# Tile assignment moved into attention's batches, row weights written right behind the slots, and a tail in which VectorE adds all result rows

## The edit

The assignment is cut in two. Its first part makes the counts (r_counted), for which TensorE now waits; the rest is spread over VectorE's work between the shared MLP and the second batch of attention, and r_start comes at its end. SyncE issues the weights of two tiles ahead of the pads and those of three behind. The row weights of groups 0, 1 and 2 are written right behind the group's slots, and ScalarE's step for group 2 moves up. In the tail VectorE adds both results of all batches, and batch 7 is finished and stored in halves; the last product of the shared MLP goes to two banks for that. Left out of the diff are declarations, and in two places blank lines.

```diff
...
 WARM = 80
-LEAN_AT = {5: 1, 11: 2, 16: 3, 22: 4}
+LEAN_AT = {5: 1, 16: 3, 22: 4}
...
 EARLIER = AHEAD + 2 * BATCH
-SUMMED = {2: EARLIER + 2, 3: EARLIER + 5, 4: EARLIER + 8, 5: EARLIER + 11, 6: EARLIER + 14, 7: EARLIER + 15}
-DOWN_FREE = {5: EARLIER + 5, 6: EARLIER + 8, 7: EARLIER + 11}
-POOL_SUMS = (0, 1)
-PE_SUM = 7
-LOADS = (2, 3, 0, 4, 1, 5, 7, 6)
-STORES = (2, 3, 4, 0, 5, 1, 6, 7)
+SUMMED = {2: EARLIER + 2, 3: EARLIER + 6, 0: EARLIER + 7, 4: EARLIER + 10, 5: EARLIER + 15, 1: EARLIER + 17, 6: EARLIER + 20}
+HALF_SUMMED = (EARLIER + 21, EARLIER + 22)
+DOWN_FREE = {5: EARLIER + 6, 6: EARLIER + 10, 7: EARLIER + 15}
+LOADS = (2, 0, 3, 4, 6, 1, 5, 7)
+STORES = (2, 3, 0, 4, 5, 1, 6)
...
+        def last_bank(n):
+            return (down_bank(BATCH - 1), bank[1])[n]
...
             sp.wait_ge(r_start, 1)
+            load_weights(0)
+            load_weights(1)
             for e in range(E):
...
                 sp.dma_start(slot_x[rows, :], pads[e * SLOTS:(e + 1) * SLOTS, :]).then_inc(padded, 16)
-            for j in range(WEIGHT_RING):
+            for j in range(2, WEIGHT_RING):
                 load_weights(j)
...
             for b in STORES:
-                if b in SUMMED:
-                    sp.wait_ge(x_add, SUMMED[b])
-                else:
-                    sp.wait_ge(f_pool, TOP * (POOL_SUMS.index(b) + 1))
+                sp.wait_ge(x_add, SUMMED[b])
                 sp.dma_start(batch(out_tiled, b), batch(x_all, b)).then_inc(stored, 16)
+            for n in range(2):
+                sp.wait_ge(x_add, HALF_SUMMED[n])
+                sp.dma_start(half(batch(out_tiled, BATCH - 1), n), half(batch(x_all, BATCH - 1), n)).then_inc(stored, 16)
             for j in range(EXPERT_TILES - ROW_RING, EXPERT_TILES):
                 sp.wait_ge(e_s[j % ROW_RING], rows_landed(j))
-            sp.wait_ge(stored, 16 * BATCH)
+            sp.wait_ge(stored, 16 * (BATCH + 1))
...
-            def add_experts(n, b):
-                pool.wait_ge(x_add, EARLIER)
-                pool.wait_ge(y_in[b], 16)
-                for k in range(TOP):
-                    if k:
-                        pool.wait_ge(f_pool, TOP * n + k)
-                    nc.gpsimd.tensor_tensor(batch(x_all, b), batch(x_all, b), y_in_sb[b][:, k, :, :], ALU.add).then_inc(f_pool, 1)
-            for n, b in enumerate(POOL_SUMS):
-                add_experts(n, b)
...
                     gelu(m + 1)
+                if m == 10:
+                    lean_of(2)
                 if n == 1 and m + 2 < ITEMS:
...
-            def choose_and_root(g, other):
+            def choose_and_root(g, other, between=None):
...
                 best_places(g)
+                if between is not None:
+                    a_low(between)
                 root_square(other)
...
-            def assign():
+            def count_tiles():
                 counts = bank[6 + LAST % 2][:, EG:EG + E]
...
                 dve.wait_ge(last_in, 16)
-                step(nc.vector.tensor_tensor(pad_at[:, :], counts, base.rearrange("p (e t) -> p e t", t=GT)[:, :, 0], ALU.add))
-                step(nc.vector.tensor_scalar(cnt_i[:, :], counts, float(SLOTS - 1), None, ALU.add))
+                nc.vector.tensor_tensor(pad_at[:, :], counts, base.rearrange("p (e t) -> p e t", t=GT)[:, :, 0], ALU.add).then_inc(r_counted, 1)
+                nc.vector.tensor_scalar(cnt_i[:, :], counts, float(SLOTS - 1), None, ALU.add).then_inc(r_counted, 1)
+                dve.wait_ge(r_counted, 2)
                 step(nc.vector.tensor_scalar(tiles_i[:, :], cnt_i[:, :], SLOTS.bit_length() - 1, None, ALU.arith_shift_right))
...
                 step(nc.vector.tensor_tensor_scan(tile_end[:, :], ones_e[:, :], tiles_f[:, :], 0.0, ALU.mult, ALU.add))
-                step(nc.vector.tensor_tensor(je(ended), over_j(tile_end[:, :]), je(tile_no), ALU.is_le))
-                step(nc.vector.tensor_reduce(owner_f[:, :], je(ended), AX.X, ALU.add))
-            def assign_rows():
-                step(nc.vector.tensor_tensor(je(since), je(ended), over_j(tiles_f[:, :]), ALU.mult))
-                step(nc.vector.tensor_reduce(began_f[:, :], je(since), AX.X, ALU.add))
-                step(nc.vector.tensor_tensor(began_f[:, :], je(tile_no)[:, :, 0], began_f[:, :], ALU.subtract))
-                step(nc.vector.scalar_tensor_tensor(began_f[:, :], owner_f[:, :], float(REGION // SLOTS), began_f[:, :], ALU.mult, ALU.add))
-                step(nc.vector.tensor_scalar(start_at[:, :], began_f[:, :], float(SLOTS), None, ALU.mult))
+            def ended_regions():
+                settle()
+                begun(nc.vector.tensor_tensor(je(ended), over_j(tile_end[:, :]), je(tile_no), ALU.is_le))
+            def owners():
+                settle()
+                begun(nc.vector.tensor_reduce(owner_f[:, :], je(ended), AX.X, ALU.add))
+            def ended_tiles():
+                settle()
+                begun(nc.vector.tensor_tensor(je(since), je(ended), over_j(tiles_f[:, :]), ALU.mult))
+            def begins():
+                settle()
+                begun(nc.vector.tensor_reduce(began_f[:, :], je(since), AX.X, ALU.add))
+            def starts():
+                settle()
+                nc.vector.tensor_tensor(began_f[:, :], je(tile_no)[:, :, 0], began_f[:, :], ALU.subtract)
                 step(nc.vector.tensor_scalar(homes_i[:, :], je(tile_no)[:, 0:ROW_RING, 0], tile_end[:, E - 1:E], None, ALU.add))
+                nc.vector.scalar_tensor_tensor(began_f[:, :], owner_f[:, :], float(REGION // SLOTS), began_f[:, :], ALU.mult, ALU.add)
                 step(nc.vector.tensor_scalar(homes_i[:, :], homes_i[:, :], ROW_RING.bit_length() - 1, None, ALU.arith_shift_right))
-                step(nc.vector.tensor_scalar(landed[:, :], homes_i[:, :], float(16 * SUB), None, ALU.mult))
+                nc.vector.tensor_scalar(start_at[:, :], began_f[:, :], float(SLOTS), None, ALU.mult)
+                nc.vector.tensor_scalar(landed[:, :], homes_i[:, :], float(16 * SUB), None, ALU.mult)
                 nc.vector.tensor_scalar(owner_at[:, :], owner_f[:, :], float(E - 1), float(P), ALU.min, ALU.mult).then_inc(r_start, 1)
...
             a_shifts(2)
-            a_normal(2)
             place(0)
             weights(0)
+            a_normal(2)
             a_stats(3)
...
             place(1)
+            weights(1)
             a_low(3)
             values(1)
-            weights(1)
             a_stats(4)
             a_moments(4)
-            choose_and_root(2, 4)
-            a_low(4)
+            choose_and_root(2, 4, between=4)
             values(2)
             place(2)
+            weights(2)
             a_shifts(4)
...
             values(3)
-            weights(2)
             nc.vector.tensor_tensor(lnb_bs2, lnb_bs2, brow[:, R_BS2:R_BS2 + D], ALU.add).then_inc(ln_bias, 1)
...
                 if b == 0:
-                    assign()
-                elif b == 1:
-                    assign_rows()
+                    count_tiles()
+                    ended_regions()
             scores_diag(0, 6)
+            owners()
             add_shared(AHEAD - 2)
...
                 states_out(b, PAIRS[b % 3][0])
+                if b == 0:
+                    ended_tiles()
+                elif b == 1:
+                    starts()
                 if 0 < b < BATCH - 1:
...
                     scores_diag(b + 2, PAIRS[(b + 2) % 3][0])
+                    if b == 0:
+                        begins()
                 elif b == BATCH - 2:
...
+            def add_last(n):
+                dve.wait_ge(d_y, BATCH + n)
+                dve.wait_ge(x_add, last_add[BATCH - 1])
+                to = half(batch(x_all, BATCH - 1), n)
+                added(BATCH - 1, nc.vector.tensor_tensor(to, to, half(last_bank(n)[:, :].rearrange("p (t d) -> p t d", d=D), n), ALU.add))
...
             add_choice(2, 1)
-            for b in range(AHEAD + 1, BATCH):
+            add_choice(0, 0)
+            for b in range(AHEAD + 1, BATCH - 1):
                 shared_product(b, 0)
                 shared_product(b, 1)
-                if b < BATCH - 1:
-                    add_choice(b - 1, 0)
-                    add_choice(b - 1, 1)
+                add_choice(b - 1, 0)
+                add_choice(b - 1, 1)
                 add_shared(b - 1)
-            add_choice(6, 0)
-            add_choice(6, 1)
-            add_shared(7)
+                if b == AHEAD + 1:
+                    add_choice(0, 1)
+                else:
+                    add_choice(6, b - AHEAD - 2)
+                if b == AHEAD + 2:
+                    add_choice(1, 0)
+            shared_product(BATCH - 1, 0)
+            add_choice(1, 1)
+            add_choice(BATCH - 1, 0)
+            shared_product(BATCH - 1, 1)
+            add_choice(BATCH - 1, 1)
+            add_shared(BATCH - 2)
+            add_last(0)
+            add_last(1)
...
             def shared_down(b):
-                if b != PE_SUM:
-                    pe.wait_ge(d_act, CS * (b + 1))
```

(23 more changed lines are left out.)

## What the kernel has to compute

```python
xn = layernorm(x)
q, k, v = (gelu(xn @ W1 + b1) @ W2 + b2 for each of q, k, v)
scores = (q @ k.T) / sqrt(128 * 256) * tril(ones)        # per sequence
attn = layernorm(scores @ v) * ln_w + ln_b
ys = geglu(xn @ Ws1 + bs1) @ Ws2 + bs2                   # a * gelu(g)
top_val, top_idx = top_k((xn @ Wr + br) / 1.5, 2)
w = softmax(top_val)
yr = sum over the two of w * (geglu(xn @ We1[e] + be1[e]) @ We2[e] + be2[e])
out = x + attn + ys + yr
```

## Baseline

| | before |
|---|---|
| median of three runs | 300.42 us (298.6 to 300.7) |
| the profiled execution | 298.63 us, span 296.8 us |
| PE busy | 284.9 us (96%) |
| PEld busy | 266.0 us (90%) |
| DVE busy | 236.9 us (80%) |
| ACT busy | 203.1 us (68%) |
| POOL busy | 167.1 us (56%) |
| chain that ended last | PE 82%, DVE 13% |

### Its profile

How to read it: one execution, slowest core, us unless ns; L and a number is a source line. 1 busy time by engine, 2 the same in 40 slices (tenths; PEclk the granted TensorE clock), 3 DMA queues, 4 the chain that set the end, 5 groups by cost and what they waited for, 6 DMA issues and landing times.

```text
span 296.8 us, 7007 instructions
## 1 busy us (share of the span) xinstructions
PE 284.9 (96%) x2215; PEld 266.0 (90%) x2215; DVE 236.9 (80%) x702; ACT 203.1 (68%) x447; POOL 167.1 (56%) x170
## 2 busy tenths in 40 slices
PE   8899799994999999999999999999999999999995
PEld 8677578674999999999999999999999999998993
DVE  4999974877366759898989898989898989865973
ACT  3697578650123447899999999999999988865230
POOL 3357747777777604587555555555555555566800
PEclk9999999999899999999999999999999999999999
DMA  6924734111558821587777887888777777739642
GB/s 201 304 85 141 208 147 128 54 50 56 164 145 256 322 73 40 193 264 251 263 249 244 238 260 246 268 244 263 242 247 258 258 252 256 248 104 390 241 141 71
DMA packets 40532, 59.85 MB, mean 202 GB/s; under 512 B 5360, under 2 KB 24432, under 8 KB 40272
## 3 DMA queue, kind: packets, MB, share of 16 engines
q1 hardware_dynamic: 35696, 49.44, 53.8%
q0 software_dynamic: 4800, 9.97, 9.4%
HBM read 45.24 MB, written 15.17 MB: 203 GB/s over the span
## 4 chain that ended last, share of the span: by engine, by line
PE 82%; DVE 13%; issue 1%; DMA 1%; ACT 1%; POOL 0%; DVEq 0%; POOLq 0%
PE bank L1333 20%; PE bank L1105 12%; PE bank L1106 12%; PE bank L1107 12%; PE bank L1254 4%; PE bank L1308 3%; PE bank L1263 3%; PE bank L1286 3%; PE bank L1177 2%; DVE stats L645 2%; PE bank L1288 2%; PE bank L1277 2%; PE bank L1180 2%; DVE xT_lo L705 1%; DVE wide L662 1%
## 5 line engine op out<-in xcount | busy, mean ns | idle before, releaser
L404 POOL DMA_INDIRECT result<-h_sb,wide x86 | 85.8, 997 | 66.6 <-ACT h_sb L566 52.3
L1105 PE MATMUL bank<-parts_hi,xT_hi 128*128 128x256 f32 x258 | 83.0, 322 | 0.2 <-DVE parts_lo L1021 0.2
L1333 PE MATMUL bank<-down,wide 128*128 128x128 f32 x516 | 78.4, 275 | 0.0
L398 POOL DMA_INDIRECT slot_x<-wide,slot x64 | 62.9, 984 | 25.2 <-issue 17.7
L560 ACT ACTIVATE gate_sb<-bank,down 128x256 f32<-128x256 f32 x129 | 61.1, 474 | 19.2 <-PE bank L1107 18.5
L1107 PE MATMUL bank<-parts_hi,xT_lo 128*128 128x256 f32 x258 | 72.8, 282 | 0.0
L1106 PE MATMUL bank<-parts_lo,xT_hi 128*128 128x256 f32 x258 | 72.6, 281 | 0.0
L1333 PEld LDWEIGHTS bank<-down,wide 128*128 128x128 f32 x516 | 68.2, 191 | 0.3 <-DVE wide L1027 0.2
L1027 DVE SCALAR_TENSOR_TENSOR wide<-bank,down,gate_sb 128x256 f32<-128x256 f32 x129 | 61.7, 478 | 3.5 <-ACT gate_sb L560 1.8
L1105 PEld LDWEIGHTS bank<-parts_hi,xT_hi 128*128 128x128 f32 x258 | 49.2, 191 | 0.6 <-DVE parts_lo L1021 0.6
L1106 PEld LDWEIGHTS bank<-parts_lo,xT_hi 128*128 128x128 f32 x258 | 49.1, 190 | 0.0
(11 more groups left out here) (133 smaller groups left out, 501.6 us busy)
## 6 DMA issues: line engine op xcount, KB each, us to landing
up<-in_expert SPq DMA_DIRECT2D x43, 384.0 KB, 3.3
down<-in_expert SPq DMA_DIRECT2D x43, 259.0 KB, 4.0
wide<-slot_x SPq DMA_DIRECT2D x43, 132.0 KB, 3.1
kT_all<-result SPq DMA_DIRECT2D x4, 512.0 KB, 5.6
v_all<-result SPq DMA_DIRECT2D x4, 512.0 KB, 10.0
out<-x_all SPq DMA_DIRECT2D x8, 256.0 KB, 2.4
slot_x<-in_pads SPq DMA_DIRECT2D x12, 132.0 KB
x_all<-in_x SPq DMA_DIRECT2D x3, 512.0 KB, 6.4
```

The costliest lines, as they stand in the source:

```text
L398: nc.gpsimd.indirect_dma_start(slot_x, bass.IndirectOffsetOnAxis(ap=slot[:, k, t:t + 1], axis=0), wide[k][:, t, :], None).then_inc(pushed[ ...
L404: nc.gpsimd.indirect_dma_start(result, bass.IndirectOffsetOnAxis(ap=xs_sb[j % ROW_RING][:, s, D:D + 1].bitcast(u32), axis=0), ys_sb[:, j % ...
L1105: mm(dst, w_high, x_high, start=True, stop=False)
L1333: last = mm(bank[u][:, s * D:(s + 1) * D], eact[:, u, c, s * P:(s + 1) * P], e2_sb[j % WEIGHT_RING][:, W_DOWN + c * D:W_DOWN + (c + 1) * D ...
```

## Forecast, written ahead of the run

SyncE, delayed by the later assignment, was to bound the first rows, and VectorE the tail. Attention's 5.5 us gain returns, middle about 1 us worse, tail about 1 us better: sum near zero, 299.8 us, range 296.0 to 302.5.

## Timing with the edit

New time over old: 1.0094, so slower.

The changed kernel takes 302.42 us (median of 12 runs, 301.21 to 305.2), the kernel before 300.19 us in the same comparison: a ratio of 1.0094, 95% interval 1.0065 to 1.0122. It is about 0.9% slower. The profiled execution took 301.21 us with a span of 299.0 us, 2.2 us more than the span before. Outside the span it took 2.2 us, the kernel before 1.8 us; every execution with the new tail shows this difference of some 0.4 us, and what it is stays open.

A forecast was written before the change was run, and what follows sets the result against it.

The forecast's parts named there:

- the hand-over to the experts: Between attention and the experts: most of the 5.5 us comes back as a stop of TensorE, about 1 us worse overall.
- Attention would run 5.5 us earlier: Before attention: TensorE goes on once counts are out, saving 3.8 us of waiting and about 1.7 us of slow matmuls.
- SyncE would end near 104.7 us and become the last: SyncE's pads and weights ahead of the experts: shifted by 7.5 us by the later assignment, ending near 104.7 us.
- Rows near 107.7 us: First expert rows land near 107.7 us; TensorE took them at 108.5 us before and could now at 103.
- 1.7 us of slow clock after the stop: After TensorE's stop for the first expert rows, a slow clock costs some 1.7 us.
- The middle about 1 us worse: From attention to the experts: the stop and slow clock outweigh attention's 5.5 us gain by about 1 us.
- The earlier row weights, written right behind the slots, no longer decide: Ahead of the experts: they bring the pushes forward 2 to 4 us, which no longer sets when rows come.
- The tail would gain about 1 us: Tail: TensorE loses 1.88 us of identity matmuls, VectorE gets six additions of 0.74 us; about 1 us gain left.
- The way to end clearly faster, rows by 104 us and a time near 295 us: Alternative ahead of the experts: SyncE's work fits the slack, rows by 104 us, whole near 295 us; faster had chance 0.28.

## Review

### Why the prediction was wrong

The prediction was 299.8 us with 296.0 to 302.5 as range; the median is 302.42 us, just inside the range, but on the slower side of the kernel before where the forecast lay on the faster. That it is still inside is owed to the width of the range; the hand-over to the experts came out 2.1 us worse than forecast.

**What decides the outcome.** The first expert rows come too late, because SyncE, which waits for the finished assignment, starts its pads and weights at 80.85 us instead of 73.30 and has three tiles' weights (1.9 MB) in the queues ahead of the rows. Their load is issued at 106.19 us, as late as before (105.98 us), and lands in 4.0 us instead of 2.0 us. TensorE, through with attention 4.75 us earlier, stands 6.44 us for the rows. With the assignment alone moved back, so that VectorE does it ahead of attention's work, the changed kernel took 296.96 us and the stop was 2.49 us; with SyncE's order alone changed, so that those weights go out behind the first rows, it took 296.51 us and the stop was 1.68 us. Each edit turns a loss of 0.9% against the kernel before into a gain, of 1.0% and 1.6%.

**Attention would run 5.5 us earlier: nearly.** The forecast was 3.8 us of waiting and 1.7 us of slow matmuls. The wait of 3.82 us fell away whole. TensorE was through 4.75 us earlier, so the rest gave 0.9 us. The slow matmuls had been worth about 1.5 us: attention took 36.2 us before, and 34.6 us with the assignment done by VectorE ahead of attention's work. In the changed kernel it took 35.2 us, so the assignment's steps among VectorE's work took some 0.6 us back.

**SyncE would end near 104.7 us and become the last: right in mechanism.** The assignment ended at 79.8 us, 80 had been forecast, and SyncE's last weights were out at 105.2 us. Before, the pushes had landed at 105.05 us (105.98 us, which the forecast took for it, is the issue of the first row load, 0.9 us behind), so the slack was 7.9 us.

**Rows near 107.7 us: this is the term that failed.** TensorE took them at 110.20 us. The forecast allowed 3.0 us from SyncE's last weights to the rows. That is what it takes with quiet queues: before, 0.9 us to the issue of the load and 2.0 us to its landing. It named the weights in the queues and put nothing on them. It took 5.0 us: 1.0 us to the issue at 106.19 us, and 4.0 us to the landing. The other 0.5 us is SyncE's later end. With those weights issued behind the rows the same load landed in 2.1 us. The Trainium skill, in "DMA: Bandwidth & Descriptors", section "Issuing engines are not separate DMA queues", says that transfers started by the scalar, sync or gpsimd engine all run on the same 16 DMA engines and interleave. The traces agree where two engines are concerned: with the assignment moved back, the last of GpSimd's pushes landed 4.3 us after its end with SyncE's weights in flight, and after 2.1 us in the kernel before. The rows and the weights ahead of them are both issued by SyncE.

**1.7 us of slow clock after the stop: right, near 1.4.** From the row transposes to the first expert matmul it took 3.05 us, against 1.60 us before, and the granted clock was 0.50 from 110 to 114 us.

**The middle about 1 us worse: it was 3.1 us worse.** The rows came 2.5 us later than forecast and the slow clock cost 0.3 us less. This is what moved the sum from near zero to 2.2 us of loss. The smaller gain in attention changed nothing, since a larger one would only have made the wait for the rows longer.

**The earlier row weights, written right behind the slots, no longer decide: right for this kernel.** The last push ended at 100.1 us, 2.8 us earlier than before, and SyncE went from its last weights to the first row load with no wait for pushes at all. With the assignment moved back and the row weights late, as they were, the kernel took 299.38 us, with both early 296.96 us: there they do decide.

**The tail would gain about 1 us: right, 1.3 us of the span and 0.9 us of the time.** The new tail alone, put on the kernel before, gave 299.46 us against 300.62 us, ratio 0.9955. TensorE lost 1.88 us of identity matmuls, and VectorE took six more additions. VectorE is the limit at the end, as forecast: its last elementwise product of the MLP ends at 293.42 us, and TensorE's last matmuls, which need it, start at 293.47 us. The additions are partly repaid, as forecast, since GpSimd no longer adds beside VectorE. Before, two additions took 3.04 us while GpSimd added, and 1.49 us where it did not; after, two take 1.47 us. The pair in question and GpSimd's adds in the kernel before, and a pair in the changed kernel:

```profile
274.78 6.04 POOL L433 TENSOR_TENSOR x_all<-x_all,kT_all 128x512 f32<-128x512 f32 x4
275.28 3.04 DVE L1084 TENSOR_TENSOR x_all<-x_all,kT_all 128x512 f32<-128x512 f32 x2
```

```profile
283.32 1.47 DVE L1104 TENSOR_TENSOR x_all<-x_all,v_all 128x512 f32<-128x512 f32 x2
```

**The way to end clearly faster, rows by 104 us and a time near 295 us, did not come.** It needed SyncE's work to fit the slack, and that overran it by 0.15 us. With the weights behind the rows the rows were taken at 107.33 us, in an execution whose attention started 1.9 us late, and the fastest run took 295.08 us.

### What to carry to other kernels

Before work is moved off one engine's path, list everyone who waits for its result. Here TensorE's wait of 3.8 us was the visible one; SyncE's queue behind the same result had 7.9 us of slack before its next wait, and the move used it up. Slack that fits the old schedule is not enough: if the next stage gets ready 4.75 us earlier, its data have to come earlier too. In a queue that is issued in order, put what the next stage needs first ahead of what it needs later: with three pairs of weights ahead of the first 132 KB of rows the change lost 0.9%, with them behind it won 1.6%.

### What the runs showed of the hardware that was not expected

After a stop of TensorE the clock was not always lower. After stops of 1.68 and 2.49 us ahead of the experts the transposes of the rows took 0.44 us and the first expert matmul came 1.65 to 1.67 us after their start; after 4.44 and 6.44 us the transposes took 0.69 us and it came after 3.05 us in both. In the changed kernel the granted clock was 0.50, which is the 1.2 GHz level, from 108 to 110 us. A long stop thus cost its length and some 1.4 us more up to there, a short one only its length. It can cost more: from the row transposes to the first matmul with an expert's down weights it was 5.41 us after both short stops, 6.80 us after that of 6.44 us, and 7.64 us after that of 4.44 us, where the clock came back later.

Some executions lose 1.5 us or more early in the program. Two stretches of the kernel before, with the granted clock ahead of the DMA share:

```profile
36.00:38.00 2.00, 1.92 (x11) 1.21 (x11) 1.79 (x8) 0.44 (x1) 1.50 (x2) 1.00 0.68 232
38.00:40.00 2.00, 2.00 (x14) 1.81 (x13) 0.98 (x5) 2.00 (x6) 1.02 (x1) 1.00 0.96 376
```

The same stretches of the kernel with the new tail alone, which does the same work in the same order up to the tail:

```profile
36.00:38.00 2.00, 1.91 (x5) 0.73 (x4) 1.80 (x9) 0.00 (x0) 1.39 (x3) 0.50 0.17 70
38.00:40.00 2.00, 2.00 (x10) 1.81 (x9) 0.59 (x3) 1.70 (x4) 0.91 (x1) 0.66 0.83 317
```

At clock 0.50 TensorE gets through 5 matmuls where it gets through 11 at 1.00, and attention starts at 73.86 us instead of 72.35. The kernels with the assignment moved back and with the weights behind the rows had such a stretch too (0.50 and 0.53 from 38 to 40 us); the changed kernel had none, so its times can be set beside those of the kernel before from the span's start. The three kernels with such a stretch are compared between milestones. What picks the one or the other way stays open.

The 0.4 us more that the 43 experts take in the changed kernel are one wait of TensorE for VectorE, well behind the stop:

```profile
120.29 0.39 PE L1143 MATMUL bank<-parts_hi,xT_hi 128*128 128x256 f32 x1 [0.37 <-DVE parts_lo L1035]
```

The kernel with the assignment moved back and the row weights late, with its stop of 4.44 us, has the same wait there, 0.45 us; those with a short stop and the kernel before have none. Why a long stop leaves it behind is not shown.
